# The output matrix applied once a part instead of once a group, and the first feed-forward gates' place in the slots

**Profile.** How to read it: one execution, slowest core, us unless ns; L and a number is a source line. 1 busy time by engine, 2 the same in 40 slices (tenths; PEclk the granted TensorE clock), 3 DMA queues, 4 the chain that set the end, 5 groups by cost and what they waited for, 6 DMA issues and landing times.

```text
span 642.5 us, 17924 instructions; the slowest of 8 cores (634.9 to 642.5 us)
## 1 busy us (share of the span) xinstructions
PE 590.3 (92%) x6167; PEld 428.1 (67%) x6167; DVE 515.7 (80%) x2069; ACT 513.9 (80%) x1564; POOL 488.6 (76%) x610
## 2 busy tenths in 40 slices
PE   5737899999999999899999999999999999999864
PEld 4513566777676777667777777767777777777653
DVE  2375898888989888898888889898988888898434
ACT  1313788998999898789898999989898989999831
POOL 1028899978888978697988898897979898988411
PEclk8856999999999999999999999999999999999986
DMA  6720132233122232121333122341223111111100
GB/s 169 193 63 17 51 80 70 56 89 92 46 77 52 63 89 80 45 71 40 81 92 88 47 77 54 81 119 40 56 61 76 47 39 40 49 40 40 38 2 20
DMA packets 58830, 42.23 MB, mean 66 GB/s; under 512 B 16246, under 2 KB 57844, under 8 KB 58612
## 3 DMA queue, kind: packets, MB, share of 16 engines
q1 hardware_dynamic: 58740, 41.08, 24.3%
HBM read 18.70 MB, written 0.33 MB: 30 GB/s over the span
## 4 chain that ended last, share of the span: by engine, by line
PE 71%; DVE 12%; ACT 12%; issue 3%; POOL 2%; DMA 1%; SPq 0%; POOLq 0%
PE bank L1017 24%; PE bank L1157 9%; PE bank L1172 8%; PE bank L1107 7%; PE bank L1046 7%; PE bank L1135 6%; PE bank L1120 6%; ACT probs L945 5%; DVE rot_memory L731 3%; ACT L945 2%; ACT square L887 2%; DVE sumsq L664 2%; ACT pT L914 1%; DMA resid<-in_x 1%; PE bank L1031 1%
## 5 line engine op out<-in xcount | busy, mean ns | idle before, releaser
L1017 PE MATMUL bank<-wqkv,X 128*128 128x512 f32 (+5 forms) x608 | 204.5, 530 | 18.3 <-DVE rot_memory L731 13.8
L945 ACT ACTIVATE probs<-scores,nbias,rnorm 128x96 f32<-128x96 f32 x448 | 203.3, 461 | 0.3
L796 POOL TENSOR_TENSOR rnorm<-sumsq,half_neg 128x8 f32<-128x8 f32 x114 | 191.3, 1678 | 9.5
L731 DVE TENSOR_TENSOR rot_memory<-bank,tables 128x512 f32<-128x512 f32 x228 | 146.4, 683 | 1.5
L772 POOL TENSOR_TENSOR probs<-probs,rsum 128x384 f32<-128x384 f32 x112 | 95.3, 851 | 53.8 <-DVE rsum L669 53.5
L887 ACT ACTIVATE square<-bank 128x512 f32<-128x512 f32 x114 | 67.9, 596 | 58.3 <-PE bank L1017 57.0
L664 DVE TENSOR_REDUCE sumsq<-square 128x8 f32<-128x512 f32 x114 | 77.8, 683 | 24.4 <-ACT square L887 21.3
L785 POOL TENSOR_TENSOR rot_memory<-rot_memory 128x256 f32<-128x256 f32 x114 | 83.2, 729 | 13.5 <-DVE rot_memory L731 13.5
L1017 PEld LDWEIGHTS bank<-wqkv,X 128*128 128x128 f32 (+2 forms) x608 | 64.2, 164 | 42.7 <-issue 17.3
L1157 PEld LDWEIGHTS bank<-oT,wo 128*128 128x128 f32 x576 | 79.6, 193 | 19.0 <-issue 13.5
L945 ACT ACTIVATION_READ_ACCUMULATOR probs<-scores,nbias,rnorm 128x1 f32 x448 | 87.3, 195 | 0.0
(11 more groups left out here) (94 smaller groups left out, 803.1 us busy)
## 6 DMA issues: line engine op xcount, KB each, us to landing
wqkv<-in_Wqkv SPq DMA_DIRECT2D x24, 384.0 KB, 4.0
vs_memory<-raw_memory SPq DMA_DIRECT2D x144, 64.0 KB, 2.0
vs_memory<-raw_memory SPq DMA_DIRECT2D x80, 96.0 KB, 2.0
vs_memory<-raw_memory SPq DMA_DIRECT2D x128, 32.0 KB, 1.9
wo<-in_Wo SPq DMA_DIRECT2D x6, 512.0 KB, 4.7
w<-in_W SPq DMA_DIRECT2D x6, 341.0 KB
rotary_sb<-in_rotary SPq DMA_DIRECT2D x1, 1152.0 KB, 8.4
w<-in_W SPq DMA_DIRECT2D x6, 128.0 KB
```

The lines of the kernel that those rows point to most:

```text
L731: last = dve.tensor_tensor(rot[:, r, :, side], heads[:, :, side].broadcast_to([P, 2, QH, DH]), tables[:, l % 2, one.table, side, :, None, ...
L796: pool.tensor_tensor(rnorm[:, u % NORM_RING, :], sumsq[:, r, 1, :], half_neg[:, 0:2 * QH], ALU.pow).then_inc(rnorm_done, 1)
L945: last = act.activation(probs[:, u % PROB_RING, h, :], scores[:, u % SCORE_RING, h, :], ACT.Exp, bias=nbias[:, u % SCORE_RING, h:h + 1], s ...
L1017: last = pe.matmul(dst[g * one.rows:(g + 1) * one.rows], X[:, WIN + one.first:WIN + one.first + one.rows], wqkv[:, one.l % 2, j, columns]. ...
```

**Starting point.**

| | before |
|---|---|
| time, median of 3 runs | 644.05 us (644.01 to 656.18) |
| the profiled execution's own time | 644.29 us |
| its span, slowest core | 642.5 us |
| spans of the 8 cores | 634.9 to 642.5 us |
| TensorE (PE) busy | 590.3 us, 92% |
| VectorE (DVE) busy | 515.7 us, 80% |
| ScalarE (ACT) busy | 513.9 us, 80% |
| GpSimd (POOL) busy | 488.6 us, 76% |
| share of the chain that ended last | PE 71%, DVE 12%, ACT 12%, POOL 2% |

**Reference program.**

```python
def attn_layer(x, Wqkv, qs, ksc, Wo):
    q, k, v = jnp.split(x @ Wqkv, 3, -1)      # each (b, n, 1024), then split by 16 heads
    q = l2norm(q) * qs
    k = l2norm(k) * ksc
    # rotary tables on q and k
    out = local_attention(q, k, v)
    return out.transpose(0, 2, 1, 3).reshape(b, n, INNER) @ Wo

def ffn_layer(x, g, bln, W1, b1, W2, b2):
    xn = (x - mu) / jnp.sqrt(var + 1e-05) * g + bln
    a, gate = jnp.split(xn @ W1 + b1, 2, -1)   # 341 columns each
    return a * jax.nn.gelu(gate, approximate=False) @ W2 + b2

for i in range(6):
    x = attn_layer(shift_tokens(x), Wqkv[i], q_scale[i], k_scale[i], Wo[i]) + x
    x = ffn_layer(shift_tokens(x), ln_g[i], ln_b[i], W1[i], b1[i], W2[i], b2[i]) + x
```

**Modification.** The attention's result is kept for a whole part (oT gets a place for each of two parts, four quads and up to 256 tokens) instead of for a unit. TensorE applies the output matrix to a part only in the slots of its second group, one quad in each of four slots, over all the tokens of the part; a pair's slots have no such matmuls. VectorE adds the residual once a part. The up-projection of the first gates (step 0) stands ahead of the output matrix in its slot, and that of the third chunk (step 2) ahead of the q and k transposes. In ScalarE's list gelus 0 and 1 stand at the end of the slot before, gelu 2 ahead of the copy of q and k, and the copy of V in that slot behind the exponentials.

```diff
...
         self.attends = kind != EARLY
-        self.ends_group = self.attends and QUADS - 1 in self.quads
+        self.completes = self.attends and g % 2 == 1
+        self.ends_part = self.completes and j == QUADS - 1
         self.table = GROUPS if kind == EARLY else g
...
     1, 2, 2, 3, 4, 4, 5, 5, 6, 6, 7, 7, 8)
-RAW_RING, V_RING, ROT_RING, NORM_RING, Q_RING, SCORE_RING, PROB_RING, PT_RING, O_RING = 6, 5, 3, 5, 2, 2, 3, 2, 2
+RAW_RING, V_RING, ROT_RING, NORM_RING, Q_RING, SCORE_RING, PROB_RING, PT_RING = 6, 5, 3, 5, 2, 2, 3, 2
 COPY_TURNS = 3
...
         blank = sb("blank", [WIN, QC])
-        oT = sb("oT", [P, O_RING, 2 * P])
+        oT = sb("oT", [P, 2, QUADS, 2, FT])
 
...
 
-        def group_of(u):
-
-            return ALL[u].l * GROUPS + ALL[u].g
+        def part_of(u):
+
+            return ALL[u].l * NCH + ALL[u].g // 2
+
+        def o_home(u):
+
+            one = ALL[u]
+            at = one.first - columns_of(part_of(u))[0]
+            home = oT[:, part_of(u) % 2, one.quads[0]:one.quads[-1] + 1, :, at:at + one.rows]
+            return home, QO_PS[:, 0:2 * P].rearrange("p (c g n) -> p g c n", c=2, g=len(one.quads))
 
...
             def load_attention(l):
-                wait(sp, y_done, (l - 1) * GROUPS)
+                wait(sp, y_done, (l - 1) * NCH)
                 sp.dma_start(wo[:, l % 2], Wo[l].rearrange("(c p) n -> p c n", p=P)).then_inc(attn_in[l % 2], 16)
...
 
-                one = ALL[u]
-                c, n = one.first, one.rows
-                dve.wait_ge(y_done, group_of(u) + 1)
+                c, n = columns_of(part_of(u))
+                dve.wait_ge(y_done, part_of(u) + 1)
                 dve.tensor_tensor(Y[0:64, c:c + n], Y_PS[0:64, 0:n], X[0:64, WIN + c:WIN + c + n], ALU.add)
...
                     dve.wait_ge(o_done, ATTENDED[u] + 1)
-                    dve.tensor_copy(oT[:, u % O_RING, :], QO_PS[:, 0:2 * P]).then_inc(o_kept, 1)
+                    dve.tensor_copy(*o_home(u)).then_inc(o_kept, 1)
 
...
                     last.then_inc(max_done, 1)
-                if (u := attending(n, YW_LAG)) is not None and ALL[u].ends_group and u < UNITS - 1:
+                if (u := attending(n, YW_LAG)) is not None and ALL[u].ends_part and u < UNITS - 1:
                     write_y(u)
...
                                        ALU.mult).then_inc(kscale_done, 1)
-                if (u := attending(n, YW_LAG)) is not None and ALL[u].ends_group and ALL[u].g == 0:
-                    pool.wait_ge(y_written, group_of(u) + 1)
+                if (u := attending(n, YW_LAG)) is not None and ALL[u].ends_part and ALL[u].g == 1:
+                    pool.wait_ge(y_written, part_of(u) + 1)
 
...
                     act.wait_ge(o_done, ATTENDED[u] + 1)
-                    act.activation(oT[:, u % O_RING, :], QO_PS[:, 0:2 * P], ACT.Copy).then_inc(o_kept, 1)
+                    act.activation(*o_home(u), ACT.Copy).then_inc(o_kept, 1)
 
...
                     keep_o(n)
-                if (f := chunk(n, 3)) is not None:
-                    gelu(f, 0)
-                    gelu(f, 1)
                 if not squares_first(n):
...
                     scale_normal(f)
+                if (f := chunk(n, 3)) is not None:
+                    gelu(f, 2)
                 if (u := unit(n, QT_LAG)) is not None:
...
                             ACT.Copy).then_inc(qk_kept, 1)
-                if (f := chunk(n, 3)) is not None:
-                    gelu(f, 2)
-                    keep_v(n)
                 if (u := attending(n, EXP_LAG)) is None and squares_first(n + 1):
...
                     last.then_inc(exp_done, 1)
-                if chunk(n, 3) is None:
-                    keep_v(n)
+                keep_v(n)
+                if (f := chunk(n, 2)) is not None:
+                    gelu(f, 0)
+                    gelu(f, 1)
                 if (c := result(n, "straighten")) is not None:
...
                 l = f // NCH
-                pe.wait_ge(y_written, l * GROUPS + 2 * (f % NCH) + 2)
+                pe.wait_ge(y_written, f + 1)
                 pe.wait_ge(y_seam, l + 1)
...
                     to_features(f)
+                if n < UNITS and (f := chunk(n, 3)) is not None:
+                    up(f, 2)
                 if (u := unit(n, QT_LAG)) is not None:
...
                     last.then_inc(s_done, 1)
-                if n < UNITS and (f := chunk(n, 3)) is not None:
-                    up(f, 2)
                 if (u := unit(n, V_LAG)) is not None:
...
                     project(VP_PS[:, 0:QC], u, slice(2, 3)).then_inc(v_done, 1)
-                if (u := attending(n, Y_LAG)) is not None:
+                if (f := chunk(n, 2)) is not None:
+                    up(f, 0)
+                if (u := attending(n, Y_LAG)) is not None and ALL[u].completes:
                     one = ALL[u]
-                    l = one.l
+                    l, w = one.l, columns_of(part_of(u))[1]
                     if unit(n, QT_LAG) is None:
...
                         pe.wait_ge(attn_in[l % 2], (l // 2 + 1) * 16)
-                        wait(pe, y_written, group_of(u))
-                    for g, j in enumerate(one.quads):
-                        for c in range(2):
-                            last = pe.matmul(Y_PS[:, 0:one.rows], wo[:, l % 2, 2 * j + c, :],
-                                             oT[:, u % O_RING, c * P + g * one.rows:c * P + (g + 1) * one.rows],
-                                             start=(j == 0 and c == 0), stop=(j == QUADS - 1 and c == 1))
-                    if one.ends_group:
+                        wait(pe, y_written, part_of(u))
+                    for c in range(2):
+                        last = pe.matmul(Y_PS[:, 0:w], wo[:, l % 2, 2 * one.j + c, :],
+                                         oT[:, part_of(u) % 2, one.j, c, 0:w],
+                                         start=(one.j == 0 and c == 0), stop=(one.ends_part and c == 1))
+                    if one.ends_part:
                         last.then_inc(y_done, 1)
...
                     last.then_inc(z_ps, 1)
-                if (f := chunk(n, 2)) is not None:
-                    up(f, 0)
 
```

**Forecast.** TensorE was taken to bound the layers: 1.24 us a part saved, less 0.5 us given back for the V copy, with a small VectorE gain, left 0.6 to 0.8 us a part, 10 to 14 us: 633 us (622 to 643).

**Outcome.** Run time went up by 4.5%.

The changed kernel takes 671.2 us (median of 4 runs) where the kernel before takes 644.03 us beside it. Over the compared runs the ratio is 1.0453, with a 95% interval of 1.0347 to 1.0559: it is slower. Its profiled execution took 672.26 us, with spans of 664.7 to 670.2 us.

A forecast was written before the change was run, and what follows sets the result against it.

The forecast's parts named there:

- What TensorE saves: Output matrix, per part: 3.84 us falls to 2.6 us, saving TensorE 1.24 us, near 20 us in 16 parts.
- The V copy's delay: ScalarE's V copy goes behind the exponentials; the next slot's probability transposes wait for it, giving back 0.5 us a part.
- the saving would arrive in the pair slots: A pair group's two slots lose their 0.84 and 1.03 us of output matmuls on TensorE.
- a way to 647 us: Rotation and key scaling hold TensorE in shortened slots, wider tile slots cost 0.2 us each, V copy delay remains: 647 us.
- The two additions fewer on VectorE: VectorE does two additions fewer, claimed as a small gain without a size of its own.

**Why the prediction was wrong.**

The forecast was 633 us (622 to 643), a gain; measured was 671.2 us, a loss of 27.2 us against the 644.03 us measured beside it and of 27.7 us against the 643.5 us of the kernel before in the later experiments. The main cause of the loss is the place of the V copy: in the slot in which the gated feed-forward's gelus run, ScalarE now copies V behind the four exponentials, and TensorE's transposes of the probabilities, which write the bank that this copy frees, wait for it. Moving that copy alone in the old kernel cost 21.5 us (665.03 against 643.5 us); putting it back in the changed kernel gave 19.4 us (651.82 us). The place of GpSimd's product with the seam column is 3.3 us more (648.52 us with both put back), and 5 us are left that the rest of the change costs where it should have gained.

- **What TensorE saves was near right, on the high side.** The prediction took 1.24 us a part off the output matrix, near 20 us. The group of the output matrix fell from 85.4 to 62.4 us busy, and four of its records of 192 columns take 0.65 us in the chain, as foretold from the up-projection's row. TensorE's busy time as a whole fell less, by 13.7 us (590.3 to 576.6), and by 1.05 us a part in a middle layer with the output matrix by part alone.
- **The V copy's delay was seen but mis-sized: 0.5 us a part forecast, 1.3 us measured.** The prediction knew that the transposes of the probabilities share the V copy's bank and would wait. It set their time behind the exponentials against exponentials that end some 0.5 us sooner. They don't end sooner. The squares of the next unit stand between the first and the second exponential and wait for TensorE's projection of that unit, so ScalarE can't run ahead: the last exponential ended 3.01 us behind the start of the projection, before the change 3.05 us. Only then come 0.36 us of copy and the transposes. TensorE has just the down-projection to fill that, and stands 1.41 us; then ScalarE stands 0.80 us for the transposes and copies pT 1.16 us after the last exponential, where before it copied pT at once. The wait is 1.4 us with the old output matrix and with the new; a layer of the old kernel grows by 3.97 us, 1.32 a part. The Trainium skill, "PSUM — Partial Sum Buffer", section "Engine vs sequencer instructions", says that ScalarE's and VectorE's queues are strict first in, first out and that matmuls complete in program order; the traces agree, with the copy starting as the last exponential ends (338.14 us in the changed kernel) and the transposes, at 338.65 us, behind the copy that ended at 338.50.
- **That the saving would arrive in the pair slots was wrong.** The prediction counted the whole 0.84 and 1.03 us as time won, less only the V copy's 0.5 us, and named VectorE's rotation only as a way to 647 us. Behind these two slots' output matmuls the next projection started just 0.50 and 0.64 us after the end of the rotation, which reads the bank that it writes. With the output matmuls gone it waits for the rotation: 37 times and 27.4 us in the changed kernel instead of 11 times and 13.8 us. With seven of eight pair matmuls left out and nothing added, the old kernel gained 10 us, where TensorE's busy time fell by 20.2 us and the matmuls' rows add up to 26. At the same time the four tile slots got wider (0.65 us for 0.44 to 0.64 us), and TensorE does bound these: a stretch with two of them grew by 0.41 us, from 10.73 to 11.14. So the output matrix by part with all other orders kept, and the seam product ahead of the power, took 643.81 to 645.84 us (1.2 us over the old kernel, ratio 1.0045 with an interval of 1.000 to 1.009), and its layer lasted 88.73 us against 88.68: what arrives from the two pair slots pays for the loss in the other four, and no more.
- **The new places of the up-projections and gelus had no term in the sum.** Putting them back too made a layer 0.69 us shorter (89.42 to 88.73 us), all of it in the stretch in which they run (11.37 to 11.14 us a part), 4.1 us over five layers; TensorE has no gap there in either kernel, its matmuls take longer in the new order. The intervals of the two kernels' ratios overlap (1.0041 to 1.0088 and 1.000 to 1.009). Why they take longer isn't shown.
- **The seam product was not seen at all.** GpSimd multiplies one column of Y in the first part of each layer. It hung on the part's first group and was long done; now it hangs on the second, behind GpSimd's 1.67 us power and 0.61 us scaling in the slot in which TensorE transposes Y, and TensorE stood 1.63 us for it in the layer looked at. Placed ahead of the power, it gave 3.4 us, less than six times 1.5 us, as 0.9 us of each wait came back as a wait for VectorE in the next slot.
- **The two additions fewer on VectorE** brought nothing that a run here shows.

In sum: 19.4 us for the V copy, 3.3 us for the seam product and 5.0 us for the rest. That these make up the 27.7 us measured shows nothing by itself, as each is the difference between one kernel and the next. What shows the first term is that the V copy's move alone cost the old kernel 21.5 us. The last 5 us agree with the 4 us of the gelus' and up-projections' places and an output matrix by part that gains next to nothing.

**What to carry to other kernels.**

The average busy time of an engine over a stretch (97% here) doesn't say that each of its slots is bound by it. Before matmuls are moved or taken away, read in each slot that gets shorter how far behind the release of its next bank the engine starts; that gap (0.50 and 0.64 us here), not the matmuls' time (0.84 and 1.03 us), is what it can give before the next wait begins. Here 0.57 us a part arrived when seven of eight of these matmuls were left out.

When an instruction is moved back in one engine's list, follow the list from the last instruction that waits for the other engine to the moved one, and on to what that engine does next: where such a round trip is longer than what the first engine has to do meanwhile, the difference is lost in every turn (1.4 us, 16 times here), though both engines stand idle in it. And when a part's work is put together into its last group, look for every small consumer that hung on the first group, as the seam product did.

**What the runs showed of the hardware.**

In the changed kernel TensorE's granted clock fell once in the middle of the layers, where the kernel before kept 1.00 throughout. Busy times and granted clock (the third figure from the end) in three stretches of 4 us:

```profile
314.00:318.00 4.00, 2.82 (x44) 2.06 (x42) 3.92 (x15) 3.88 (x13) 3.84 (x6) 1.00 0.51 123
318.00:322.00 4.00, 3.54 (x12) 2.34 (x12) 2.07 (x15) 0.98 (x3) 3.53 (x7) 0.57 0.32 59
322.00:326.00 4.00, 4.00 (x51) 2.62 (x48) 3.55 (x17) 3.94 (x15) 2.48 (x4) 1.00 0.21 53
```

TensorE had been busy for 2.82 us of the 4 us before the fall and had stood 1.63 us for the seam product, until 318.46; then the clock was 0.57 on average, so mostly the lower of its two levels, 1.2 GHz, and the next projection took 1.91 us where others of its kind take 1.12. Six of the eight cores had this one drop, of 3.4 us. The stretch from the third layer to the fourth lasted 95.12 to 95.16 us on these and 94.05 and 94.07 on the other two, so the drop cost 1.1 us. None had one at the same waits of the later layers (1.43 us long in the next), and no core of the kernel before had one between the first part and the end of the layers. With the seam product placed earlier no core had such a drop, whether the V copy was put back or not. But the seam's wait isn't the only one that can bring it: with the pair groups' output matmuls left out all eight cores had one that began at 263 to 267 us, with the V copy moved alone four cores one at 269 to 274 us, and with it put back in the changed kernel five cores one at 308 to 310 or 491 to 492 us. It is a small cost that comes on top of the waits' own length.
